# Three fp32 products of a fused attention and mixture-of-experts layer, split by weight columns

## The edit

Each matmul of `keys`, `attend` and `gate` becomes four. The stationary operand is cut in quarters of 32 columns, and each quarter writes its own 32 partitions of the same PSUM tile; all 128 rows and the whole moving operand are used by each. Nothing else is changed. `ROWS` is 32 and `RG` is 4.

```diff
@@ keys(b)
-                        m = pe.matmul(psK[:, a * K2:(a + 1) * K2], wT["wk"][:, c, a * P:(a + 1) * P], ctxT[:, c], start=(c == 0), stop=(c == DC - 1))
+                        for j in range(RG):
+                            r0 = j * ROWS
+                            m = pe.matmul(psK[r0:r0 + ROWS, a * K2:(a + 1) * K2], wT["wk"][:, c, a * P + r0:a * P + r0 + ROWS], ctxT[:, c],
+                                          start=(c == 0), stop=(c == DC - 1), skip_group_check=True)
@@ attend(i, u, b, g)
-                    m = pe.matmul(psB[:, h * VW:(h + 3) * VW], probT[:, c], vbd[:, u, c].rearrange("p h d -> p (h d)"),
-                                  start=(c == 0), stop=(c == CH - 1), skip_group_check=True)
+                    for j in range(RG):
+                        r0 = j * ROWS
+                        m = pe.matmul(psB[r0:r0 + ROWS, h * VW:(h + 3) * VW], probT[:, c, r0:r0 + ROWS], vbd[:, u, c].rearrange("p h d -> p (h d)"),
+                                      start=(c == 0), stop=(c == CH - 1), skip_group_check=True)
@@ gate(i)
-                    m = pe.matmul(psL, xn2T[:, c], gate_sb[:, c], start=(c == 0), stop=(c == DC - 1))
+                    for j in range(RG):
+                        r0 = j * ROWS
+                        m = pe.matmul(psL[r0:r0 + ROWS], xn2T[:, c, r0:r0 + ROWS], gate_sb[:, c], start=(c == 0), stop=(c == DC - 1), skip_group_check=True)
```

## The program it belongs to

```python
# x (32,256,256), ctx (32,77,256), mask (32,77)
Q = heads(layernorm(x) @ Wq.T + bq); K = heads(ctx @ Wk.T + bk); V = heads(ctx @ Wv.T + bv)
energy = einsum('bhqd,bhkd->bhqk', Q, K) / 4
energy = where(mask == 0, -1e10, energy)
a = einsum('bhqk,bhkd->bhqd', softmax(energy), V)
x = x + tanh(g_xattn) * (merge(a) @ Wfc.T + bfc)
y = layernorm(x)
w, idx = top_k(y @ gate_kernel, 2); w = softmax(w)          # 8 experts
f_n = (silu(y @ w0[n]) * (y @ w1[n])) @ wo[n]               # 256 -> 512 -> 256
x = x + tanh(g_ffn) * sum over the two chosen n of w * f_n
```

## Baseline

| | |
|---|---|
| median of 3 runs | 1259.88 us (1256.14 to 1266.1) |
| the profiled execution | 1258.05 us, span 1256.5 us |
| TensorE matmuls busy | 1177.8 us, 94% |
| TensorE weight loads busy | 1026.4 us, 82% |
| VectorE busy | 961.8 us, 77% |
| ScalarE busy | 709.3 us, 56% |
| GpSimd busy | 729.2 us, 58% |
| TensorE's share of the chain that ended last | 91% |
| of it `attend` (L1484) / `keys` (L1407) / `gate` (L1518) | 11% / 2% / 2% |

### One profiled run, no edit

One profiled execution on the slowest core, in us unless ns is written; L12 is line 12 of the kernel. 1 busy time (PEld: TensorE's weight loads), 2 busy tenths in 40 slices (PEclk: granted clock), 3 DMA queues, 4 the chain that ended last, 5 costly groups with the idle time before them and its releaser, 6 DMA issues.

```text
span 1256.5 us, 35396 instructions
## 1 busy us (share of the span) xinstructions
PE 1177.8 (94%) x9474; PEld 1026.4 (82%) x9475; DVE 961.8 (77%) x2702; ACT 709.3 (56%) x1652; POOL 729.2 (58%) x1134
## 2 busy tenths in 40 slices
PE   4999999999999999996199999999989999999994
PEld 3899999999999999985188888888878888888883
DVE  4788888988888888883444478888868888888882
ACT  2688888888888888873033344444434444444441
POOL 3267777777777777774334445555545555555552
PEclk9999999999999999995599999999989999999996
DMA  5134444433343444456478877766796766677672
GB/s 159 32 132 146 148 134 137 139 118 125 119 140 132 142 143 144 146 167 194 151 212 215 208 115 118 120 120 123 122 190 123 123 120 117 118 121 120 122 119 26
DMA packets 193899, 169.58 MB, mean 135 GB/s; under 512 B 130996, under 2 KB 174548, under 8 KB 191668
## 3 DMA queue, kind: packets, MB, share of 16 engines
q1 hardware_dynamic: 158592, 112.54, 33.4%
q0 software_dynamic: 32064, 52.46, 21.6%
q10 hardware_dynamic: 3188, 3.89, 1.2%
HBM read 68.95 MB, written 70.27 MB: 111 GB/s over the span
## 4 chain that ended last, share of the span: by engine, by line
PE 91%; DMA 2%; issue 2%; DVE 2%; ACT 1%; POOL 1%; ACTq 1%; POOLq 0%; DVEq 0%
PE banks L1651 29%; PE psB L1484 11%; PE psB L1672 10%; PE psT L1472 6%; PE psB L1675 5%; PE psG L1502 5%; PE psA L1423 4%; PE banks L1457 3%; PE psB L1407 2%; PE psG L1630 2%; PE psA L1430 2%; PE psT L1518 2%; PE psA L1440 2%; PE psG L1494 2%; PE psG L1512 1%
## 5 line engine op out<-in xcount | busy, mean ns | idle before, releaser
L1651 PE MATMUL banks<-w_all,etT 128*128 x1620 | 430.8, 403 | 3.4 <-DVE etT L1345 2.3
L633 POOL DMA_INDIRECT out_dram<-ey,eid x135 | 216.4, 1603 | 220.7 <-PE psG L1630 120.0
L1651 PEld LDWEIGHTS banks<-w_all,etT 128*128 128x128 f32 x1620 | 287.7, 190 | 52.6 <-DVE etT L1345 2.7
L909 ACT ACTIVATE ey<-psB,ewt 128x256 f32<-128x256 f32 x135 | 64.2, 476 | 195.9 <-PE psB L1675 195.9
L620 POOL DMA_DIRECT2D et<-routed_rows x135 | 102.9, 762 | 103.4 <-issue 103.1
L568 POOL DMA_INDIRECT routed_rows<-rows,slot x128 | 126.2, 986 | 60.7 <-DVE slot L1155 32.2
L1484 PE MATMUL psB<-vbd,probT 128*128 128x51 f32 x1280 | 157.7, 271 | 0.0
L1484 PEld LDWEIGHTS psB<-vbd,probT 128*128 128x128 f32 x1280 | 155.2, 194 | 0.0
L1672 PE MATMUL psB<-w_all,hgT 128*128 x540 | 148.6, 397 | 4.7 <-DVE ey L1355 3.9
L881 ACT CAST etT<-psG 128x256 fp32r<-128x256 f32 x135 | 50.6, 375 | 154.3 <-PE psG L1630 151.9
L707 ACT COPY probT<-psT 128x512 f32<-128x512 f32 (+1 forms) x192 | 98.8, 515 | 63.3 <-PE psT L1472 58.5
(11 more groups left out here) (177 smaller groups left out, 2408.6 us busy)
## 6 DMA issues: line engine op xcount, KB each, us to landing
split_weights<-w_part SPq DMA_DIRECT2D x16, 1536.0 KB, 6.2
w_all<-split_weights SPq DMA_DIRECT2D x28, 768.0 KB, 4.8
et<-routed_rows POOLq DMA_DIRECT2D x135, 129.0 KB
xb<-in_x_dram SPq DMA_DIRECT2D x32, 256.0 KB, 3.3
w_raw<-in_L_ffn_w_kernel_dram SPq DMA_DIRECT2D x32, 256.0 KB
out_dram<-x SPq DMA_DIRECT2D x64, 128.0 KB, 1.8
w_raw<-in_L_ffn_wo_kernel_dram SPq DMA_DIRECT2D x16, 256.0 KB
cb<-in_ctx_dram SPq DMA_DIRECT2D x32, 77.0 KB
```

The source lines that it names most:

```text
L633: gp.indirect_dma_start(out=out, out_offset=bass.IndirectOffsetOnAxis(ap=eid[:, u % 8:u % 8 + 1], axis=0), in_=ey[:, u % 4, :], in_offset= ...
L1651: m = pe.matmul(banks4[:, bank], etT[:, u % 2, a, c], weight(e, c, w, n), start=(j == 0), stop=(j == len(steps) - 1))
```

## A guess before measuring

Attention was taken as bound by TensorE, the three products by loading weights. A gain of 2.8 us a batch less 1.5 for shape switches nets 1.3, 42 us over 32 batches, a little less: 1222 us, range 1180 to 1305.

## On the chip

Run time went down by 2.4%.

The changed kernel takes 1229.75 us (median of 10 runs, 1223.25 to 1234.2) against 1260.16 us before (also 10 runs; the 1259.88 us above is the median of the first three): ratio 0.9758, 95% interval 0.973 to 0.9785. The profiled execution took 1223.78 us, span 1222.2 us.

What follows compares the result with a forecast made beforehand.

Steps and rivals of the forecast that it cites:

- the scores: In the scores, row quarters run side by side: four loads of 91 ns fit in 0.10 us, 24 more follow at 26 ns.
- main rival: Column quarters run one after another, four cost the old 106 ns, switches stay: 48 us, 1305 us; slower by over 1% 0.36.
- That TensorE bound the stage: In attention, 100 to 500 us, TensorE has no idle time, so its gain comes off nearly in full.
- The cost of a set: Four column quarters cost stream plus some issue: 55 ns for the values, 75 for the keys, 40 for the gate.
- The sum of the three: Values' product, keys and gate together fall from about 5.9 us a batch to 3.1, a gain of 2.8.
- Switching the array's shape: Six added excursions a batch, four in the values' product, one in first gate, one in gate with keys: 1.5 us.
- A little less as VectorE and ScalarE come to be waited for: Over 32 batches the 42 us gain shrinks a little because VectorE and ScalarE are waited for: 1222 us.
- The experts' stage is untouched: The stage with the experts was expected not to be touched by the change.

## Review

### Why the prediction was right

Splitting the values' product, the keys and the gate into four column quarters made the kernel 30 us faster (1260.16 to 1229.75 us, ratio 0.9758); 38 us were forecast (1222), with a range of 1180 to 1305.

**The main cause** is that the four quarters run side by side in TensorE. A record of the values' product, a load of 128 weight columns and its matmul, cost 106 ns. Its stream of 51 columns needs only 43, and the gate's records with 8 columns cost about as much (85 to 112 ns), so the load set the pace. A set of four quarters costs 47 ns. The size of the loads isn't what does it: with the same quarters issued quarter by quarter instead of in turn, the same loads took 1.06 us instead of 0.43 for 32 of them, and the kernel took 1293.05 us in its one execution, slower than before. The forecast rested on another product of the kernel, the scores, where quarters of 32 rows were seen side by side, and carried that over to column quarters. Its main rival, that quarters which share all 128 rows run one after another, did not happen; by its own terms that was 1260 + 48 = 1308 us, not the 1305 put down.

**That TensorE bound the stage** was right. It was busy for all of 100 to 500 us, and a steady batch fell by 1.36 us, from 17.04 to 15.68 (put at 17.1), against 1.3 forecast.

**The cost of a set** was put at 55 ns for the values, 75 for the keys and 40 for the gate, from the length of the stream. The values' sets follow each other at 47 ns, the keys took 0.56/8 = 70, the gate 0.24/4 = 60 with its entry in it. The sum of the three was put at 3.1 us a batch. In the chain it is 2.49 + 0.56 + 0.24 + 0.24 = 3.53 us, because this count has the start of each excursion into the quarters' shape in it; the sets alone make 40 x 47 + 8 x 70 + 8 x 60 ns = 2.92 us.

**Switching the array's shape** was put at 0.25 us an excursion, six a batch, 1.5 us. The traces show it as 0.17 us of idle load path at an entry into the values' product and as longer neighbours: the output projection 1.06 to 1.10 us for 0.93, a transpose pair 0.37 for 0.24. Gross, the three products fell by 5.95 - 3.53 = 2.42 us a batch and TensorE's whole chain by 1.48, so 0.94 us stand in the neighbours. With the 3.53 - 2.92 = 0.61 us inside the products that makes 1.55 us, close to the forecast. A small part of it may be waiting: the output projection starts 0.14 to 0.30 us after the ScalarE copy that it needs, where it started 0.65 to 0.70 us after it. Most of what the keys and the gate gained went this way: with only these two split a batch lost 0.30 us and the kernel took 1245.5 us (ratio 0.9885). With only the values' product split a batch lost 1.22 us and the kernel took 1223.47 us (ratio 0.9683, interval 0.9636 to 0.973), no slower than the whole change.

**"A little less as VectorE and ScalarE come to be waited for"** was right. TensorE's own chain would allow 15.56 us, the batch takes 15.68; over 32 batches that is 4 us, as much as the forecast took off. The two partial savings, 1.22 and 0.30, add up to 1.52 and together give 1.36. With the transpose between two groups of the values' product moved ahead of them, so that one excursion a batch is gone, TensorE's busy share fell from 98.65 to 97.89% and the period stayed the same (15.67 us). Where TensorE waits can be read: its idle time in a steady batch stands mainly ahead of the transposes behind the keys. They start 0.17 us after ScalarE's copy of the gate's logits (L733) has ended, in each of 16 batches read one by one; before the change they started 0.57 us after it. The keys take 0.39 us less, and the copy is no longer done in time. ScalarE comes to it straight behind its exponential (L711), which works on what VectorE has written. The chain that ended last has VectorE in it too: of 31.36 us for two batches it spends 22.5 on TensorE (296.90 to 319.41) and the rest on VectorE's part (up to 328.26). So after the change the batch is bound by a chain over both, and no longer by TensorE alone. Whether faster work on VectorE or ScalarE would shorten it was not tried.

**What was missed** lies outside a steady batch. "The experts' stage is untouched" failed in the trace: it took 639.8 us against 634.6. TensorE stands still there for 7.46 us, about 300 us into the stage, where a rolled loop ends and unrolled code begins:

```profile
891.57 1.22 PE L1658 MATMUL banks<-w_all,etT 128*128 x2 [7.46 <-DVE etT L1345]
```

Before, the same place showed two shorter waits:

```profile
924.53 1.19 PE L1651 MATMUL banks<-w_all,etT 128*128 x2 [2.30 <-DVE etT L1345]
...
927.20 0.69 PE L1630 MATMUL psG<-ident,et 128*128 128x128 f32 x2 [1.48 <-DMA et<-routed_rows]
```

That is 3.7 us more of waiting. Another wait, for the routed rows' DMA some 110 us into the stage, takes 1.78 us where it took 0.28. All of TensorE's idle time in the stage grew from 9.9 to 15.5 us.

What TensorE waits for in the 7.46 us is a late transfer. The chain that ended last goes back from it over VectorE to a DMA that transposes a tile of the hidden values (`hT`). This one took 15.62 us from issue to landing, where the median in this kernel is 3.2:

```profile
874.83 15.62 DMA hT<-hs
890.45 0.02 issue
890.47 0.74 DVE hT L1341
891.21 0.31 DVE etT L1345
891.52 0.04 issue
891.57 1.22 PE banks L1658 x2
```

VectorE sat idle for 10.01 us for it, and takes the tile that TensorE needs (`etT`) only after it. At the same place in the kernel before VectorE waited for this DMA too, but 4.57 us:

```profile
923.43 0.74 DVE L1341 COPY hT<-hT 128x1024 uint16<-128x1024 uint16 x1 [4.57 <-DMA hT<-hs]
```

In both kernels ScalarE issues loads of expert weights (`w_all`) there, from 874.73 us after and from 912.86 before; from 884.1 to 891.5 us of the changed kernel's trace the 16 DMA engines are 97% taken, by three queues. The three other kernels with the values' product split have the same DMA in the chain, with 19.71, 17.84 and 16.60 us; TensorE stands still for 11.50, 9.64 and 8.27 us there, and the stage takes 643 to 644 us. The one without that split shows two waits of 0.57 and 2.37 us, and 632 us. Why the transfer lands later when the values' product is split was not tried and stays open.

A second stall sits in the attention stage, 2.58 us in the middle of a run of matmuls, with no semaphore behind it. The granted clock behind it is 0.68 over 10 us, so TensorE is at 1.2 instead of 2.4 GHz for most of it, and that batch took 20.5 us instead of 15.6. The matmuls behind the stall, and the busy times with the clock:

```profile
110.81 0.60 PE L1443 MATMUL psA<-vparts,pick_key 77*128 77x48 bf16 x11 [2.58 <-issue]
```

```profile
110.00:120.00 10.00, 9.19 (x163) 7.72 (x163) 4.68 (x19) 5.82 (x15) 5.14 (x10) 0.68 0.42 133
```

That this stall is a wait for instructions is argued and no run tested it. The trace supports it: between 108 and 111 us the two instruction queues show four packets, at 108.56, 109.04, 109.12 and 109.77, and one of the two moved 0.62 MB in the whole execution where it moved 0.46 before. The longer experts' stage and this batch make 10 us together.

The two places don't explain the 8 us between forecast and result by themselves. In the two profiled executions the span fell by 34.3 us, 3.7 less than forecast, with 10 us lost in these two places and 4.4 us gained ahead of the attention stage's first values' projection and behind its last, which the forecast didn't have either. The medians fell by 30.4 us; the profiled execution of the changed kernel (1223.78 us) is one of its fastest, and what the slower ones lose no trace shows. So the mechanism and its size per batch were foreseen, while the total came as near as it did partly by luck.

### What to carry to other kernels

A product whose weight load is longer than its stream (here 106 ns against some 43, in fp32) can be split in four column quarters, if consecutive matmuls go to different quarters; the order of the loops decides between a gain of 30 us and a loss of 32. Gather such products into long runs, since each entry and each exit cost 0.1 to 0.2 us here: a product of 8 records gained little, one of 40 nearly everything. And look outside the steady batch, where this kernel lost 10 us that no batch shows, and at which engine is next: TensorE's chain fell by 1.48 us a batch and 1.36 came through.

### What was not expected of the hardware

- Quarters that use all 128 rows load and stream side by side, with most starts 5 to 8 ns apart. The Trainium skill, TensorE: Matmul & The Clock Gate, Part 3, says that weight loads overlap with matmuls in flight only when the row group differs; here all quarters have the same row group, and 16 loads with their matmuls fit in 0.19 us. The measurement decides.
- Issued quarter by quarter, the product still overlapped in part: 32 records took 1.06 us, not 32 x 45 ns = 1.44.
- The four kernels with the values' product split stood still for 7.5 to 11.5 us at one place of the experts' stage that the change doesn't touch, the two without it for 2.9 and 3.8 us. In the four it was a transposing DMA that took 15.6 to 19.7 us, where the changed kernel's median is 3.2; why is open.
